# One causal-mask matmul for each bank of scores in the row-maximum pass

**Profiler page.** One profiled execution on the slowest core, in us unless ns is written; L12 is line 12 of the kernel. 1 busy time (PEld: TensorE's weight loads), 2 busy tenths in 40 slices (PEclk: granted clock), 3 DMA queues, 4 the chain that ended last, 5 costly groups with the idle time before them and its releaser, 6 DMA issues.

```text
span 1196.7 us, 24802 instructions
## 1 busy us (share of the span) xinstructions
PE 1026.5 (86%) x7094; PEld 798.3 (67%) x7095; DVE 769.9 (64%) x1688; ACT 497.6 (42%) x955; POOL 370.1 (31%) x381
## 2 busy tenths in 40 slices
PE   3779898896998979989883299999999999999995
PEld 1546565564665646566552188898989898888995
DVE  5967767886677877787225275757575757556553
ACT  1035434343353444435540045444545444544542
POOL 3000102103012040210222545545454555454442
PEclk9779989999799999989886599999999999999998
DMA  7240120211202112020101232324232323321211
GB/s 233 53 140 22 29 63 4 54 36 23 71 3 54 36 23 69 4 72 19 38 2 35 86 99 45 80 57 102 39 102 39 101 39 71 72 35 33 42 31 15
DMA packets 51417, 65.05 MB, mean 54 GB/s; under 512 B 10592, under 2 KB 40098, under 8 KB 51092
## 3 DMA queue, kind: packets, MB, share of 16 engines
q1 hardware_dynamic: 35364, 46.30, 12.9%
q0 software_dynamic: 15984, 17.86, 9.0%
HBM read 33.91 MB, written 18.02 MB: 43 GB/s over the span
## 4 chain that ended last, share of the span: by engine, by line
PE 59%; DVE 20%; issue 9%; DMA 4%; ACT 4%; SPq 1%; DVEq 1%; POOL 1%; ACTq 0%; POOLq 0%
PE S L1487 13%; PE PV L1509 7%; PE S L1509 7%; DVE nmax L842 5%; PE S L1289 5%; PE PV L1339 5%; PE T L1306 4%; PE T L1229 4%; PE M L1229 3%; PE M L1363 2%; DMA out<-yrow,slot_now 2%; PE M L1260 2%; PE T L1317 2%; PE S L1291 2%; DVE st L750 1%
## 5 line engine op out<-in xcount | busy, mean ns | idle before, releaser
L632 ACT ACTIVATE prob<-T 128x512 f32<-128x512 f32 x320 | 189.1, 598 | 261.4 <-PE T L1306 259.2
L842 DVE TENSOR_REDUCE nmax<-S 128x1 f32<-128x384 f32 (+3 forms) x352 | 208.9, 634 | 70.3 <-PE S L1291 68.2
L1487 PE MATMUL S<-W,xgT 128*128 x852 | 218.2, 405 | 9.5 <-DVE xgT L1165 8.5
L1289 PE MATMUL S<-KS,Q 128*128 128x384 f32 (+3 forms) x512 | 171.2, 397 | 37.1 <-DMA Q<-qlo 17.2
L725 ACT ACTIVATE hTs<-hT 128x512 fp32r<-128x512 f32 x142 | 88.7, 624 | 251.5 <-DVE hT L1193 251.5
L1487 PEld LDWEIGHTS S<-W,xgT 128*128 128x128 f32 x852 | 157.0, 190 | 45.1 <-issue 13.8
L574 POOL DMA_INDIRECT out<-yrow,slot_now x71 | 114.8, 1617 | 170.3 <-DVE yrow L1182 158.9
L1193 DVE TENSOR_TENSOR hT<-T,biasT 128x512 f32<-128x512 f32 x142 | 91.3, 684 | 115.9 <-PE T L1229 115.9
L1306 PE MATMUL T<-Q,K 128*128 128x384 f32 (+3 forms) x512 | 161.0, 380 | 0.0
L492 POOL TENSOR_TENSOR rstd<-veps,minus_half 128x4 f32<-128x4 f32 x16 | 16.4, 1026 | 418.7 <-DVE veps L757 418.7
L1289 PEld LDWEIGHTS S<-KS,Q 128*128 128x128 f32 x512 | 109.1, 216 | 46.6 <-issue 25.2
(11 more groups left out here) (156 smaller groups left out, 1394.3 us busy)
## 6 DMA issues: line engine op xcount, KB each, us to landing
raw<-in_L_ffn_W SPq DMA_DIRECT2D x16, 1024.0 KB, 5.2
Q<-qhi SPq DMA_DIRECT2D x128, 64.0 KB, 2.0
xres<-in_L_attn_x SPq DMA_DIRECT2D x8, 512.0 KB, 4.5
Q<-qlo SPq DMA_DIRECT2D x64, 64.0 KB, 2.0
out<-xres SPq DMA_DIRECT2D x8, 512.0 KB, 2.9
xn_rows<-xh SPq DMA_DIRECT2D x8, 512.0 KB, 2.9
xg<-xn_rows,tok_now POOLq DMA_INDIRECT x71
out<-yrow,slot_now POOLq DMA_INDIRECT x71
```

Of the source, the lines that this page charges most:

```text
L632: act.activation(prob[:, k, :], TT[k % 2][:, :], ACT.Exp).then_inc(exps, 1)
L842: dve.tensor_reduce(nmax[:, qt, h:h + nh], S[n % 3][:, 0:nh * w].rearrange("p (h w) -> p h w", h=nh), AX.X, ALU.max, negate=True).then_inc ...
L1289: pe.matmul(S[n % 3][:, w * i:w * i + w], QQ[par][:, h // 2, P * qt:P * qt + P], KS[h % 2][:, 0:w], start=True, stop=True)
L1487: last = pe.matmul(S[c][:, :], xgT[par][rows][:, P * k:P * k + P], Wf[:, bass.ds(2 * WE * half + WE * part + F * k + 512 * c, 512)], start ...
```

**Timings so far.**

- median of 3 executions: 1197.38 us (1191.95 to 1197.74)
- the profiled execution: its time, its span: 1198.53 us, 1196.7 us
- PE (TensorE matmuls) busy over the span: 1026.5 us, 86%
- PEld (TensorE weight loads): 798.3 us, 67%
- DVE (VectorE): 769.9 us, 64%
- ACT (ScalarE): 497.6 us, 42%
- L1289, scores of the first pass, 512 matmuls: 171.2 us busy, mean 397 ns
- L1291, their masks, 512 matmuls: 121.0 us busy, mean 243 ns
- L842, row maxima on VectorE, 352 reductions: 208.9 us busy, mean 634 ns

**Task.**

```python
def _L0_attn_ref(x, Wq, bq, Wk, bk, Wv, bv, Wo, bo):
    ...
    q = apply_rope(q)
    k = apply_rope(k)
    att = jnp.einsum('bhqd,bkd->bhqk', q, k) / jnp.sqrt(jnp.float32(D))
    causal = jnp.tril(jnp.ones((T, T), dtype=bool))
    att = jnp.where(causal[None, None], att, jnp.float32(-jnp.inf))
    att = jax.nn.softmax(att, axis=-1)
    out = jnp.einsum('bhqk,bkd->bhqd', att, v)
    ...
x = x + _L0_attn_ref(_layernorm(x, axis=-1), ...)
x = x + _L0_ffn_ref(_layernorm(x, axis=-1), ...)
```

**Patch.** In each bank of the first pass the score matmuls of all heads now come first; only the first of them carries the start flag. One mask matmul follows, whose output is the last 128 columns of every head (a strided view of the bank) and whose moving operand is the triangle read once for each head. In banks of one head the two matmuls stay as they were, save for their flags.

```diff
                 for i in range(nh):
                     h = h0 + i
                     pe.matmul(S[n % 3][:, w * i:w * i + w], QQ[par][:, h // 2, P * qt:P * qt + P],
-                              KS[h % 2][:, 0:w], start=True, stop=True)
-                    last = pe.matmul(S[n % 3][:, w * i + P * qt:w * i + w], identb,
-                                     cstb[:, CB_S + 3 * P:CB_S + 4 * P], start=False, stop=True,
-                                     skip_group_check=True)
+                              KS[h % 2][:, 0:w], start=(i == 0), stop=False, skip_group_check=True)
+                squares = S[n % 3][:, 0:nh * w].rearrange("p (h w) -> p h w", h=nh)[:, :, w - P:w]
+                triangle = cstb[:, CB_S + 3 * P:CB_S + 4 * P].unsqueeze(1).broadcast_to([P, nh, P])
+                last = pe.matmul(squares, identb, triangle, start=False, stop=True, skip_group_check=True)
                 last.then_inc(s_full, 1)
```

**Predicted.** Attention was taken as bound by TensorE alternating with VectorE. Bank savings of 7 + 3 = 10 us, 11 with lower-clock stretches, times 7/8 x 0.65 gave 6 us less: 1191 us, range 1184 to 1198.

**Effect.** New time over old: 0.9941, so faster.

The changed kernel took 1190.11 us in the median of 14 executions (1185.61 to 1191.46), against 1196.39 us for the kernel before in the same rounds (14 executions, 1191.84 to 1200.79): a ratio of 0.9941, 95% interval 0.9926 to 0.9957. It is 0.6% faster. The profiled execution took 1189.53 us, with a span of 1187.7 us. One later execution of the kernel before had a granted clock of 0.44 and took 2457.79 us; it is left out of every figure here.

What follows compares the result with a forecast made beforehand.

Steps and rivals of the forecast that it cites:

- The size of the saving in the banks: First pass: 0.11 us less per two-head bank, some 0.1 per four-head bank, 10 us of TensorE's time in all.
- the price before: Two-head bank at full clock before the change: about 0.48 us, at 0.17 + 0.07 us a head.
- The price after: Two-head bank after the change: 2 x 0.12 + 0.13 = 0.37 us.
- The share that reaches the end: Behind the first entry, the chain holds 78 of some 122 us of scores and masks; about 0.65 of savings counts.
- The experts and the first entry: Expert stage untouched; the first entry's banks, an eighth, run ahead of all else and wait for VectorE, so save nothing.
- The way to the other side: 128-column scores at 0.12 us or more, slower strided masks, VectorE no earlier: about 1204 us; chance of slower 0.09.

**Why the prediction was right.**

The forecast was 1191 us (range 1184 to 1198), by less time for the turns between scores and masks; the kernel took 1190.1 us, against 1196.4 before. **The main cause of the gain is the order: TensorE no longer turns from a score to a mask and back within a bank.** At full clock a two-head bank went from 0.43 to 0.37 us and a four-head bank from 0.69 to 0.63. With the order alone changed (scores first, then still one mask for each head) the banks took 0.36 and 0.63 us and the kernel 1190.85 us. That four masks become one adds nothing in such a bank: four in a row took 0.24 us, the wide one 0.23. Where a two-head bank follows a four-head bank directly, it adds 0.07 us to the 0.13 that the order saves (1.18 us before, 1.05 with the order alone, 0.98 with wide masks); in the kernel's time that can't be told from noise.

How the saving reached the end was not as forecast. A good part of the gain (2.6 to 4 us by the estimates below) came with less time at the lower clock, of which the forecast had no term; what came straight from the time saved in the banks, 1.4 to 4.0 us, is less than the 6 us forecast. Two terms were too large, one was missing, and they cancelled: that the total came out within 1 us was luck in good part.

- **The size of the saving in the banks: too large.** The forecast had 0.11 us for a two-head bank and 0.1 for a four-head bank, 10 us over 64 and 32 banks. A bank by itself saves 0.06 to 0.07, the pairs of a four-head and a two-head bank 0.20 for the two; with 14 such pairs in the seven steps behind the first entry, that is an estimated 7 to 8 us. For two heads the step that failed was the price before, 0.48 us, which took twice the 0.17 + 0.07 of a head inside the bank; the first score of a bank behind other work takes only 0.12. The price after, 0.37, was right. For four heads the prices were forecast as 0.73 to 0.64 and are 0.69 to 0.63.
- **The share that reaches the end: too large.** The forecast took 0.65, the part of the scores' and masks' time that the chain of waits held. Such a share tells who held the chain, not what happens when that piece shrinks: TensorE's wait for VectorE's row maxima grew from 12.5 us to 17.5 (15.5 in a second profile), while some of its other waits shrank. Single steps show the net. Attention takes one batch entry in a step. In the fifth step, where both kernels had a clock of 0.98, TensorE was busy for 0.7 us less (63.1 to 62.4) and the step became 0.2 us shorter (72.9 to 72.7; in a second profile of the changed kernel again 72.7). In two more steps with equal clocks before and after it was 0.2 and 0.3 us. So at equal clock about a third of what TensorE saved came through. An added cost came through better: with every mask issued twice, a step at 0.98 took 1.9 us more for 3.5 us added.
- **The clock: missing.** The forecast took it as given. Over 57 executions before and 26 after, the mean granted clock was 0.9372 and 0.9410. The two levels being 1.2 and 2.4 GHz, that is 150 us at the lower before and 140 after (twice the missing share of the span). By the slope within each kernel, -690 us per unit of clock, 2.6 of the 6.6 us of gain in the means go with the clock; by the second step (74.5 us at 0.91, 70.2 at 0.98, thus 4.3 us for some 10 us at the lower level) it would be nearly 4. Put the other way, the steps at equal clock leave the direct part at 1.4 to 2.1 us (seven steps of 0.2 to 0.3).
- **The experts and the first entry.** The expert stage was left as it was (545.6 and 546.3 us), as forecast. The forecast also let the banks of the first batch entry, which run ahead of all other work, count for nothing. That stays open: with only those banks put back to the old form the kernel took 1191.9 us against 1190.0, and the means differ by 1.6 us with a standard error of 1.0.
- **The way to the other side**, a strided wide mask slower than plain columns, did not come: 0.23 us for 512 columns, 0.06 for 128.

The Trainium skill, page "TensorE: Matmul & The Clock Gate", section "Weight-path perf modes — Fast Weight Load (FWL) and DoubleRow", says that weights other than fp32 load about twice as fast. The trace agrees in kind: the bf16 identity took 96 ns to load, a score's 4-byte weights 191 (medians). That fits a turn back to a score exposing part of the longer load, but no run here changed the load's type, so how the turn costs its time is argued, not shown.

The Trainium skill's same page, section "HAM oscillation — how this bites in real kernels", prices time at the lower clock at half its length. By that the 10 us less at the lower level would be worth an estimated 5 us. The runs show less, 0.29 us for each us by the slope over the executions (690/(2 x 1190)) and 0.4 by the second step. That other engines set the pace in part of these stretches would account for it, but is not shown.

What stays open is why the clock is higher after. It is in every kernel with the new order or a part of it (0.9398 to 0.9410), in every set of rounds, and it is highest where TensorE got more to do (0.949 with masks twice). A fit can't tell how much of the time followed the clock and how much the clock followed the time. So 4.0 us at equal clock and 2.6 with the clock is a split by correlation, and the three steps at equal clock, which would give the direct part 1.4 to 2.1 us, don't agree with it. What is shown is that the new order makes the kernel faster, and that it saves the time in the banks; by which of the two ways most of the 6.6 us came is not.

**What to carry over.**

Put small matmuls of one kind in a row and those of the other kind behind them: in these banks the order was worth more than merging them. The share of the chain that a piece holds is no measure of what comes through when it shrinks; here 0.65 was counted, and about a third came through in the steps that can be compared. On one or two profiles compare only stretches with the same granted clock; a step's clock was worth 4 us here, the whole change 6.6.

**What the runs showed of the hardware.**

A wait of much the same length was followed by the lower clock in one kernel and by full clock in the other. Before, TensorE waited 1.48 us for a row maximum and then ran at the lower level, each score and mask half as fast (timeline: start us, us, then the idle time before and who ended it):

```profile
318.39 0.58 PE L1289 MATMUL S<-KS,Q 128*128 128x256 f32 x1 [1.48 <-DVE nmax L842]
318.77 0.33 PE L1291 MATMUL S<-cstb 128*128 128x128 bf16 x1
```

After, it waited 1.67 us at the same place of the program and went on at full clock:

```profile
311.89 0.50 PE L1289 MATMUL S<-KS,Q 128*128 128x256 f32 x2 [1.67 <-DVE nmax L842]
312.23 0.28 PE L1293 MATMUL S<-cstb 128*128 128x256 bf16 x1
```

The windows of the work behind that wait show the level. Before, 0.50:

```profile
318.40:325.00 6.60, 6.60 (x33) 4.65 (x33) 4.77 (x11) 2.15 (x4) 0.43 (x1) 0.50 0.30 103
```

after, 1.00:

```profile
311.80:318.00 6.20, 6.11 (x49) 3.77 (x50) 5.78 (x14) 2.61 (x5) 0.53 (x1) 1.00 0.32 107
```

And work added to TensorE raised its clock: doubling the masks put 28 us on the engine (eight times the 3.5 us of a step), the mean clock rose from 0.941 to 0.949, and the kernel became 12 us longer in the mean.
